# A combining stage with a chain of 11 steps for 13, and another row order for stored sign results

**Profiler page.** How to read it: one execution, slowest core, us unless ns; L and a number is a source line. 1 busy time by engine, 2 the same in 40 slices (tenths; PEclk the granted TensorE clock), 3 DMA queues, 4 the chain that set the end, 5 groups by cost and what they waited for, 6 DMA issues and landing times. The chain is left out here.

```text
span 1464.4 us, 33993 instructions
## 1 busy us (share of the span) xinstructions
PE 1059.9 (72%) x7597; PEld 894.3 (61%) x7598; DVE 909.1 (62%) x4088; ACT 814.1 (56%) x2068; POOL 886.9 (61%) x962
## 2 busy tenths in 40 slices
PE   0787888860888988999999919999999933544100
PEld 0566777750677877888888816777777733543100
DVE  3689889972586666677777737789898730012222
ACT  0798898940444545655555516888788713543100
POOL 1378677772666666146666667767776570057776
PEclk9999999965899999999999959999999855555555
DMA  4323334523566666555555234544342105779643
GB/s 181 125 71 111 130 129 137 166 71 102 165 188 196 197 185 186 171 184 172 176 178 177 75 128 136 154 128 133 116 127 76 45 30 101 148 156 224 157 128 119
DMA packets 232340, 204.32 MB, mean 140 GB/s; under 512 B 93348, under 2 KB 174248, under 8 KB 231976
## 3 DMA queue, kind: packets, MB, share of 16 engines
q1 hardware_dynamic: 173576, 144.45, 34.1%
q0 software_dynamic: 25088, 44.09, 10.0%
q10 hardware_dynamic: 33568, 14.68, 4.3%
HBM read 89.74 MB, written 104.99 MB: 133 GB/s over the span
## 5 line engine op out<-in xcount | busy, mean ns | idle before, releaser
L944 POOL DMA_INDIRECT y_d<-yo,y_row x144 | 137.9, 957 | 123.2 <-DVE y_row L1111 98.1
L1697 POOL DMA_INDIRECT ye<-yb_d,slot x128 | 126.3, 987 | 125.3 <-DMA yb_d<-yb_s 86.9
L1018 PEld LDWEIGHTS bank<-w_s,hidT 128*128 128x128 f32 x1152 | 147.9, 191 | 52.6 <-issue 44.1
L1018 PE MATMUL bank<-w_s,hidT 128*128 x1152 | 156.1, 279 | 27.9 <-issue 22.7
L928 POOL DMA_INDIRECT xe_d<-x1s,ix x128 | 130.6, 1020 | 57.2 <-issue 29.8
L1314 POOL DMA_INDIRECT sorted_d<-sx,slot x128 | 125.4, 980 | 58.6 <-issue 34.2
L1762 DVE TENSOR_TENSOR oe<-ye,rows_b 128x512 f32<-128x512 bf16 x32 | 22.5, 702 | 219.5 <-DMA ye<-yb_d,slot 219.5
L480 POOL DMA_INDIRECT xe_d<-xn,ix x128 | 130.6, 1020 | 37.3 <-issue 35.0
L1049 ACT ACTIVATE gate<-bank 128x256 f32<-128x256 f32 x288 | 94.8, 381 | 104.6 <-PE bank L998 75.7
L1307 POOL DMA_INDIRECT yg<-y_d,slot x128 | 125.2, 978 | 45.6 <-issue 36.0
L1092 DVE COPY hidT<-bank 128x512 f32<-128x512 f32 x144 | 99.5, 691 | 82.2 <-PE bank L1007 76.5
(11 more groups left out here) (258 smaller groups left out, 2969.5 us busy)
## 6 DMA issues: line engine op xcount, KB each, us to landing
xg<-xe_d SPq DMA_DIRECT2D x288, 66.0 KB
y_d<-yo SPq DMA_DIRECT2D x72, 128.0 KB
sorted_d<-zeros SPq DMA_DIRECT2D x32, 288.0 KB
xa<-in_xt_dram SPq DMA_DIRECT2D x32, 256.0 KB
xd<-in_xt_dram SPq DMA_DIRECT2D x32, 256.0 KB
x_d<-xo SPq DMA_DIRECT2D x32, 256.0 KB, 3.3
x1s<-x_d SPq DMA_DIRECT2D x32, 256.0 KB, 3.3
sgn_d<-sg SPq DMA_DIRECT2D x32, 256.0 KB
```

The source lines that it names most:

```text
L944: pool.indirect_dma_start(y2_d, bass.IndirectOffsetOnAxis(ap=y_row[:, r, k:k + 1], axis=0), yo[:, r, k, :], None).then_inc(y2_sc[r], 16)
L1018: last = mm(by[:, k * P:(k + 1) * P], hidT[:, r % 4, k, c * P:(c + 1) * P], w3_s[:, bass.ds(experts[k], 1), c, :].rearrange("p a c -> p (a ...
L1697: pool.indirect_dma_start(ye[:, t % 8, j, :], None, yb_d, bass.IndirectOffsetOnAxis(ap=slot1[:, t * G + j:t * G + j + 1], axis=0)).then_in ...
```

**Old kernel.**

| what | before |
| --- | --- |
| median of 3 runs | 1470.24 us (1468.47 to 1474.09) |
| profiled execution, own time | 1466.15 us |
| its span in the profile | 1464.4 us |
| busy over the span: PE, DVE, ACT, POOL | 1059.9, 909.1, 814.1, 886.9 us |
| mean granted TensorE clock | 0.849 |
| gathers of the combining stage (L1307), 128 | 125.2 us busy, 978 ns each; 45.6 us idle before them, 36.0 of it issue |
| scatters of the combining stage (L1314), 128 | 125.4 us busy, 980 ns each; 58.6 us idle before them, 34.2 of it issue |
| gathers of the last stage (L1697), 128 | 126.3 us busy, 987 ns each; 125.3 us idle before them, 86.9 of it waiting for the stores of yb_d |
| matmuls of the last stage (L1716), 512 | 73.6 us busy, 309 ns each |
| copies out of PSUM in the last stage (L1735), 128 | 68.6 us busy, 584 ns each |

**Computes.**

```python
x = x + _L0_gnn_ref(_layernorm(x), adj, ...)
x = x + _L0_ffn_ref(_layernorm(x), ...)          # top 2 of 16 experts
# _L1_gnn_ref
h = relu(x @ w1_loop + adj @ (x @ w1_neigh) + b1)
h = relu(h @ w2_loop + adj @ (h @ w2_neigh) + b2)
x = (x + h) * 0.5
# _L1_ffn_ref
gate = sigmoid(x @ proj_w.T + proj_b) > 0.5      # 8 bits per token
w = sum over the open gates e of weight[e]       # one of 256 sums
y = (sign(x) @ sign(w)) * scale
```

**Patch.** Every engine's list of works in the combining stage has new lags and a new order; the last works on VectorE have lag 11 instead of 13, and GpSimd scatters at lag 17 instead of 19. The block patterns are loaded at the start of the last stage on ScalarE's queue instead of at the end of the combining stage on SyncE's. The results of a step are stored with row-in-block first, so that a partition's 16 rows of 256 bytes lie together (4 KB); five small VectorE operations work out the row of each token from its slot, and GpSimd gathers with these rows.

```diff
@@ -1215,7 +1215,7 @@
              "x2 rstd xn transposed xnT neighbours neighboursT h1 h1T z2 z2_copied h2 xm x3 rstd3 xn3 sign transposed3 xn3T "
              "gate onehot onehot_turned onehotT counted new_blocks blocks_summed maps looked_up same_pattern ranks slots").split()]
         c_sc, c_out, c_link = sems("c_scatter"), sem("c_scattered"), sem("c_link")
-        c_sg, c_bp = sem("c_signs_loaded"), sem("c_block_patterns")
+        c_sg = sem("c_signs_loaded")
         c_v0, c_nb, c_nb3, c_zb, c_xs, c_st, c_x3s, c_st3, c_gbit, c_pat, c_root, c_root3 = [sem("c_" + n) for n in (
             "zeroed shift shift3 gate_biased x2_sum stats x3_sum stats3 gate_bits pattern root root3").split()]
         scope.append(ExitStack())
@@ -1288,14 +1288,10 @@
                     alone(sp, ticks["sync"])
                     sp.dma_start(x2_d[:, bass.ds(t * GW, GW)], x3[:, r, :]).then_inc(c_x3[r], 16)
 
-                steps(sp, [(0, load), (6, store_x)], NG)
+                steps(sp, [(2, load), (9, store_x)], NG)
                 for r in range(4):
                     sp.wait_ge(c_x3[r], 16 * (NG // 4 + 1))
-                first_rows = sorted_d.rearrange("(k b) c -> k b c", b=PB)[:, 0, P:P + 2].bitcast(I32)
                 sp.wait_ge(c_sg, 16 * NG)
-                wait_done(sp, c_out, NG - 1)
-                sp.dma_start(block_pat[:, :].unsqueeze(2), first_rows.rearrange("(o k) c -> o k c", o=1), allow_slow_non_contiguous=True).then_inc(c_bp, 16)
-                sp.wait_ge(c_bp, 16)
 
             @block.gpsimd
             def _(pool):
@@ -1318,7 +1314,7 @@
                     pool.wait_ge(c_sc[t % 4], (t // 4 + 1) * (16 * G))
                     pool.sem_inc(c_out, 1)
 
-                steps(pool, [(21, scattered), (19, scatter), (0, gather)], NG, ring=NG)
+                steps(pool, [(0, gather), (17, scatter), (19, scattered)], NG, ring=NG)
 
             @block.vector
             def _(dve):
@@ -1463,7 +1459,7 @@
                 v.memset(opened[:, 0, :], 0.0).then_inc(c_v0, 1)
                 v.memset(blocks[:, 0, :], 0.0).then_inc(c_v0, 1)
                 dve.wait_ge(c_v0, 5)
-                steps(dve, [(7, of4(shifts(c_p2, mv3, ve3, nb3, c_nb3))), (5, of4(add_x3)), (0, combine), (13, of4(open_blocks)), (10, of4(biased)), (10, of4(open_gates)), (5, of4(stats_of(nc, vt, x3, c_x3s, stats3, c_x3r, c_st3))), (0, of4(stats_of(nc, vt, x2, c_xs, stats, c_x2, c_st))), (13, of4(ranks)), (2, of4(half)), (5, of4(moments(nc, vt, stats3, c_st3, mv3_of, c_x3r))), (13, slots), (1, of4(inverses(c_root, ve, c_p1))), (10, of4(patterns)), (6, of4(inverses(c_root3, ve3, c_p2))), (11, of4(onehots)), (1, of4(shifts(c_p1, mv, ve, nb, c_nb))), (0, of4(moments(nc, vt, stats, c_st, mv_of, c_x2))), (12, of4(new_blocks))], NG, ring=8)
+                steps(dve, [(4, of4(add_x3)), (6, of4(shifts(c_p2, mv3, ve3, nb3, c_nb3))), (0, combine), (11, of4(open_blocks)), (8, of4(biased)), (8, of4(open_gates)), (0, of4(stats_of(nc, vt, x2, c_xs, stats, c_x2, c_st))), (4, of4(stats_of(nc, vt, x3, c_x3s, stats3, c_x3r, c_st3))), (0, of4(moments(nc, vt, stats, c_st, mv_of, c_x2))), (11, of4(ranks)), (4, of4(moments(nc, vt, stats3, c_st3, mv3_of, c_x3r))), (8, of4(patterns)), (0, of4(inverses(c_root, ve, c_p1))), (5, of4(inverses(c_root3, ve3, c_p2))), (10, of4(new_blocks)), (0, of4(shifts(c_p1, mv, ve, nb, c_nb))), (11, slots), (9, of4(onehots)), (2, of4(half))], NG, ring=8)
 
             @block.scalar
             def _(act):
@@ -1542,7 +1538,7 @@
                     wait_free(act, c_gate, t, 2)
                     s_.activation(xn4T[:, r % 2, :], bT4[:, :], ACT.Copy).then_inc(c_xn4T, 1)
 
-                steps(act, [(2, of4(norm)), (6, of4(roots(c_x3r, mv3, ve3, c_root3))), (4, of4(copy_z2)), (1, of4(roots(c_x2, mv, ve, c_root))), (8, of4(norm4)), (3, of4(relu1)), (9, of4(copy_T4)), (10, sign4), (12, of4(onehotT)), (2, of4(copy_T)), (2, of4(copy_u))], NG, ring=8)
+                steps(act, [(1, of4(norm)), (5, of4(roots(c_x3r, mv3, ve3, c_root3))), (3, of4(copy_z2)), (0, of4(roots(c_x2, mv, ve, c_root))), (6, of4(norm4)), (2, of4(relu1)), (7, of4(copy_T4)), (9, sign4), (10, of4(onehotT)), (1, of4(copy_u)), (1, of4(copy_T))], NG, ring=8)
 
             @block.tensor
             def _(pe):
@@ -1660,7 +1656,7 @@
                             last = mm(looked[:, j, :], ohT[:, r - 1 + j // G, j % G, h, :], maps[:, r // 2, h, j, :], start=h == 0, stop=h == 1)
                     last.then_inc(c_look, 1)
 
-                steps(pe, [(13, sum_blocks), (13, same), (4, second), (3, neigh1), (12, count_up), (13, look_up), (2, tr), (9, tr4), (4, neigh2), (12, turn), (2, spread), (9, gates)], NG)
+                steps(pe, [(11, sum_blocks), (11, same), (3, second), (11, look_up), (10, count_up), (7, tr4), (2, neigh1), (3, neigh2), (10, turn), (1, spread), (1, tr), (7, gates)], NG)
         end_stage()
         scope.pop().close()
 
@@ -1669,7 +1665,7 @@
         b_in, b_st = sems("b_in"), sems("b_st")
         b_y, b_ya = sem("b_y"), sem("b_y_copied")
         e_x, e_y, e_st = sems("e_x"), sems("e_y", 8), sems("e_st")
-        e_o, e_l = sem("e_out"), sem("e_link")
+        e_o, e_l, e_ix, b_bp = sem("e_out"), sem("e_link"), sem("e_index"), sem("block_patterns")
         scope.append(ExitStack())
         BG = TG * NB
         NT = PT // TG
@@ -1678,6 +1674,9 @@
         xsT, yb_s = sb("xsT", [P, 4, TG * P], BF16), sb("yb_s", [PB, 4, BG, P], BF16)
         xe, ye, oe = sb("xe", [P, 4, GW]), sb("ye", [P, 8, G, P], BF16), sb("oe", [P, 4, GW])
 
+        row_of = sb("row_of", [P, BATCH], I32)
+        block_of, step_of = sb("block_of", [P, BATCH], I32), sb("step_of", [P, BATCH], I32)
+
         def last_step(t):
             rows = (t * G // GS + 1) * GS * P
             return ((PAT * (PB - 1) + rows) // PB - 1) // BG
@@ -1685,6 +1684,7 @@
         with nc.Block() as block:
             @block.gpsimd
             def _(pool):
+                pool.wait_ge(e_ix, 5)
                 for k in range(last_step(0) - 3, last_step(0)):
                     pool.wait_ge(b_st[k % 4], 16 * (k // 4 + 2))
 
@@ -1695,7 +1695,7 @@
                     wait_free(pool, e_o, t, 8)
                     for j in range(G):
                         pool.indirect_dma_start(ye[:, t % 8, j, :], None, yb_d,
-                                                bass.IndirectOffsetOnAxis(ap=slot1[:, t * G + j:t * G + j + 1], axis=0)).then_inc(e_y[t % 8], 16)
+                                                bass.IndirectOffsetOnAxis(ap=row_of[:, t * G + j:t * G + j + 1], axis=0)).then_inc(e_y[t % 8], 16)
 
                 steps(pool, [(0, gather)], NG, ring=NG)
 
@@ -1703,6 +1703,7 @@
             def _(pe):
                 mm = nc.tensor.matmul
                 pe.sem_inc(b_y, CREDIT)
+                pe.wait_ge(b_bp, 16)
 
                 def apply(q, r):
                     t = group(q, r)
@@ -1722,6 +1723,8 @@
 
             @block.scalar
             def _(act):
+                first_rows = sorted_d.rearrange("(k b) c -> k b c", b=PB)[:, 0, P:P + 2].bitcast(I32)
+                act.dma_start(block_pat[:, :].unsqueeze(2), first_rows.rearrange("(o k) c -> o k c", o=1), allow_slow_non_contiguous=True).then_inc(b_bp, 16)
                 act.sem_inc(b_ya, CREDIT)
                 for r in range(4):
                     act.sem_inc(b_st[r], 16)
@@ -1741,7 +1744,7 @@
                     t = group(q, r)
                     wait_done(act, b_ya, 2 * t + 1)
                     alone(act, ticks["scalar"])
-                    act.dma_start(yb_d[bass.ds(t * (TG * P), TG * P), :].rearrange("(k p) o -> p k o", p=PB),
+                    act.dma_start(yb_d[bass.ds(t * (TG * P), TG * P), :].rearrange("(p k) o -> p k o", p=PB),
                                   yb_s[:, r, :, :]).then_inc(b_st[r], 16)
 
                 steps(act, [(0, y), (0, store)], NT)
@@ -1752,6 +1755,12 @@
             def _(dve):
                 v = nc.vector
                 dve.sem_inc(e_o, CREDIT)
+                link = Links(dve, e_ix)
+                link.then(v.tensor_scalar(block_of[:, :], slot1[:, :], PB.bit_length() - 1, None, ALU.arith_shift_right))
+                link.then(v.tensor_scalar(step_of[:, :], slot1[:, :], (PB * BG).bit_length() - 1, None, ALU.arith_shift_right))
+                link.then(v.tensor_scalar(row_of[:, :], slot1[:, :], float(BG), None, ALU.mult))
+                link.then(v.scalar_tensor_tensor(row_of[:, :], block_of[:, :], float(1 - PB * BG), row_of[:, :], ALU.mult, ALU.add))
+                link.then(v.scalar_tensor_tensor(row_of[:, :], step_of[:, :], float(PB * BG - BG), row_of[:, :], ALU.mult, ALU.add))
                 link = Links(dve, e_l, 1)
 
                 def add(q, r):
```

**Outcome.** Run time went down by 0.75%.

The new kernel takes 1458.09 us (median of 6 runs, 1456.11 to 1460.44) against 1469.63 us (6 runs, 1467.4 to 1474.09) for the kernel before: a ratio of 0.9925, 95% interval 0.9909 to 0.9941, or about 11 us less. The two profiled executions are only 6.5 us apart (spans 1464.4 and 1457.9 us): the one of before, 1466.15 us by its own time, lies 3.5 us under its median, the one of after, 1459.62 us, 1.5 us over. In the eight traces of this study the combining stage's first gather is issued anywhere from 858.6 to 864.3 us, though nothing ahead of it differs. So stretches are compared here, not positions, and a gain in us is the timed ratio times the median of before wherever a kernel was timed. One execution of the kernel before ran in a slow state, at 2860.93 us, and is left out of medians and ratios.

A forecast was written before the change was run, and what follows sets the result against it. The prediction took GpSimd's back-to-back indirect transfers to bind the combining stage's middle, and its gathers to run back to back to the end. It summed 8 + 3 + 4 = 15 us off 1470, so 1455 us, range 1436 to 1470.

The forecast's parts named there:

- GpSimd binds the middle and loses 11 us while the chain drains: Combining stage: 9 transfers, or 11 us, lost in the drain; chain and scatter two steps earlier recover most, 8 us.
- The block patterns' load now overlaps the transposing load: Between combining and last stage: the two loads overlap, saving 3 us, the smaller part of 10.5 us.
- In the first 17 steps of the last stage the pace stays: Start of last stage: TensorE does not seem to wait for transfers, so these steps keep their pace.
- the store that releases the first gather lands 1.6 us sooner: Last stage: with 4 KB pieces this store, which took 3.6 us, may take 2.
- the gathers gain 2 us from less crowded DMA engines: Last stage: gathers take 0.99 us each against 0.94 undisturbed; at most 6 us to gain, 2 taken.
- The five new VectorE operations: Ahead of the last stage's first gather: they precede it and cost nothing.
- The rival: Combining stage: VectorE and ScalarE wait inside each of 32 steps, 0.6 us each, 19 us, 1474 us; chance of slower 0.07.
- its three terms: Whole kernel: 8 us from the combining stage, 3 from the overlapping loads, 4 from the wide stores.

**Why the prediction was right, and where it was not.**

It forecast 15 us less, 1455 us, in a range of 1436 to 1470; measured were 1458.09 us against 1469.63, 11.5 us less by the medians.

**The main cause: with the new lists of works the slots of the last groups come out sooner, in part at least because the chain that makes them is two steps shorter.** With nothing changed but the lists of the combining stage, the kernel was 8.5 us faster (ratio 0.9942, interval 0.9918 to 0.9966), and the stores of 4 KB pieces alone brought 2.2 us (0.9985). The product of the two ratios is 0.9927; the whole change has 0.9925. GpSimd needs 1.26 us for each of its 256 indirect transfers of the stage, and stands still only in the stage's fill and drain, while it waits for VectorE to write the slots by which it scatters: 21.4 us before, 13.6 us after. VectorE writes the slots for a pair of groups at a time, 16 pairs in all. The last wait is for the 12th pair; it ended at 1156.2 us before and 1150.0 us after, and in both kernels the 40 scatters that were left followed back to back.

**GpSimd binds the middle and loses 11 us while the chain drains; a shorter chain and an earlier scatter recover most of it, 8 us: about right in size, but the limit was named wrongly, and of the two means only one worked.** The trace gives 6.2 us for the stage, the timed run 8.5 (5 to 12). GpSimd did issue back to back through the middle, but nothing waited for it: VectorE's last wait for a gather ended at 891.0 us, and from 900 to 1120 us TensorE was busy for 217.5 of 220 us. The chain sets when slots come, and GpSimd is the slower one only for the last 40 scatters. Its waits in the drain were 15.2 us, not 11, and 9.6 of them stayed, so the smaller part was recovered; that 8 us came out is partly luck. With GpSimd's scatter two steps earlier and all else as before, the kernel took 1471.77 us against 1471.58 (ratio 1.0005, interval 0.9993 to 1.0016): GpSimd only waited longer, 22.6 us in all. With everything but GpSimd's list changed the kernel kept 6.2 us. How much of the gain is the number of steps stays open: with two steps put back but the new orders inside the steps, 3.2 us were left (ratio 0.9978, interval 0.9957 to 0.9998), and the 12th pair's slots came 293.5 us after the stage's first gather, between the 297.1 of before and the 286.9 to 290.7 of the traces with 11 steps. That points to a share of both, the steps and the orders.

**The block patterns' load now overlaps the transposing load, 3 us: this step failed.** It read the 10.5 us between the issue of that load and the first transposing load as if the load were in the way. In the kernel before, the load landed after 3.6 us, but GpSimd's DRAIN instruction at the end of the stage, begun at the same time, took 8.9 us, and the barrier waited for it; SyncE's waits show 5.2 us more behind the 3.0 us for the patterns, and in all eight traces the transposing load is issued 1.7 us after that drain's end. Taken out, the load freed nothing: the last scatter's end to the first transposing load took 11.9 us before and 12.2 after. At its new place it stands ahead of TensorE's first read of patterns, which had run beside the transposing load. The first matmul came 4.7 us after the issue of the transposing load instead of 3.7, and with the load of patterns put back 3.9. About half of that is the read, which now ends the wait (the matmul starts 0.78 us after the transposing load has landed, instead of 0.23); the other half is the transposing load itself, which landed after 3.96 us instead of 3.49, and the other traces spread from 3.1 to 3.8 there. The term was +3 and measured about -1.

**In the first 17 steps of the last stage the pace stays, the store that releases the first gather lands 1.6 us sooner, and the gathers gain 2 us from less crowded DMA engines, 4 us in all: the sum was too high, and each part was placed wrongly.** Measured were 2.2 us with the stores of 4 KB pieces alone (interval 0.3 to 4.3 us), and 3.7 us in that kernel's trace ahead of the first gather (74.7 to 71.0 us). The pace did change: 62.7 to 59.9 us over sixteen steps, because TensorE's reads of block patterns between its matmuls became shorter, 23.3 to 20.5 us for the first 17. The reasoning had seen that no wait for a transfer was named there, and took the rest as fixed; the rest held a read that changes with the stores. The store that releases the first gather gained 0.5 us. The gathers gained nothing: 164.1 us from the first to the last before, 163.6 with these stores alone, 165.3 in the new kernel. The five new VectorE operations did cost nothing: they ended at 1213.6 us, 72 us ahead of the first gather.

**The rival, that works of one step would wait for each other and cost 19 us, did not show.** From the slots of the first pair to those of the tenth it took 164.2 us before and 163.9 after. The first slots are written 102.5 us after the stage's first gather before and 94.0 after, 8.5 us sooner; the 12th pair's only 6.4 us sooner, 297.1 and 290.7. The 2.1 us between lie in the last two pairs (30.4 and 32.8 us), where the chain already drains; why isn't shown.

So the sum came out 3.5 us too high by the medians, and 4 by the ratio. The runs give about 8.5, -1 and 2.2 us for its three terms, 9.7 together for a measured 11, within their intervals: most of the miss is the 3 us for a load that was hidden and the 1 us that its move cost, and the stores gave 2 us less than forecast.

**What to carry to other kernels.**

In a software pipeline, look at the two ends: find the last wait of the engine that ends the stage, ask what makes the thing it waits for, and shorten that chain; an earlier turn of the waiting engine gave nothing here. An engine that issues without a pause need not be the limit: ask first who waits for it. Before a transfer is moved away from a stage's end, look at what else the barrier waits for; the load beside the long drain was free here, and at the start of the next stage it wasn't. "Issue" and short gaps between matmuls can hold an engine's own reads of registers, so a gap without a named wait is not a fixed cost.

**What the runs showed of the hardware.**

- GpSimd's drain after a stage with 256 indirect transfers took 8.9 to 9.2 us in the eight traces, counted from the landing of its last scatter; after the two earlier stages 3.3 and 3.7 us. It is on the path of the barrier: the next stage's first load is issued 1.65 to 1.68 us after its end in all eight. It took 8.87 us where GpSimd's list begins with the wait for landed scatters, and 9.20 where it begins with the gather; what else sets its length wasn't tried.
- A read of 16 values into TensorE's registers took at least 1.10 us; with stores of 256-byte pieces under way many took 1.2 to 1.8 us (median 1.24 us of the 32 before), and with 4 KB pieces the median was 1.11 us.
- On ScalarE's queue, issuing a store of 64 pieces of 4 KB took 0.48 us, and one of 1,024 pieces of 256 bytes 0.63 us (medians of 32).
- An indirect transfer issued from GpSimd took 0.94 to 0.96 us (medians) and the pause to the next 0.30 us, for gathers and scatters alike, when it waited for nothing.
